# Inverse roots of a windowed-attention stage computed by column reductions, keys copied by VectorE, and a new order of the work

### Which function is being tuned?

```python
def _layer(x, wqkv, qs, ksc, wo, lg, lb, w1, b1, w2, b2):
    b, n, _ = x.shape
    h = shift_token(x)
    qkv = h @ wqkv
    q, k, v = jnp.split(qkv, 3, axis=-1)
    to_heads = lambda t: t.reshape(b, n, HEADS, DIM_HEAD).transpose(0, 2, 1, 3)
    q, k, v = (to_heads(q), to_heads(k), to_heads(v))
    q = l2norm(q) * qs
    k = l2norm(k) * ksc
    q, k = rotary_xpos(q, k)
    o = local_attention(q, k, v)
    o = o.transpose(0, 2, 1, 3).reshape(b, n, INNER)
    x = x + o @ wo
    h = shift_token(x)
    mu = h.mean(-1, keepdims=True)
    var = h.var(-1, keepdims=True)
    h = (h - mu) / jnp.sqrt(var + 1e-05) * lg + lb
    h = h @ w1 + b1
    a, g = jnp.split(h, 2, axis=-1)
    h = a * jax.nn.gelu(g, approximate=False)
    x = x + h @ w2 + b2
    return x
...
x = L0_attn_x
x = x + _L0_attn_ref(_layernorm(x, axis=-1), L0_attn_ln_gamma, ...)
x = x + _L0_ffn_ref(_layernorm(x, axis=-1), L0_ffn_wqkv, ...)
```

### What was edited?

The eight root steps now work on one buffer `root` of 8 columns for each value, and all but three of them are written as a reduction (maximum, product or sum) over neighbouring columns. The guess is still a tensor-scalar operation and the two reciprocals remain; the second reciprocal writes one value into four columns, so that a sum over five columns gives y + 4t, four times the earlier result. The constants of the rotary table and the MLP's gamma are divided by 4 for it. The floors (1e-24 and the epsilon) stand in a second column of `ss` and a third of `mv`, set once. The MLP's two values go through the same instructions as the 16 of a unit of a later round (18 columns), where there is such a unit; for the last pairs they are done alone. The copy of the transposed keys from PSUM moves from ScalarE to VectorE. The lists of all engines are in a new order, and the loop has 21 rounds instead of 22. The lists of SyncE, GpSimd, TensorE and ScalarE are left out below; VectorE's is whole.

```diff
-def root_step(dve, bufs, x, floor, plus, i):
-
-    arg, y, t = bufs
-    if i == 0:
-        return dve.tensor_scalar(arg, x, floor, plus, ALU.max, ALU.add)
+def root_step(dve, work, rn, i):
+
+
     if i == 1:
-        return dve.tensor_scalar(y.bitcast(I32), arg.bitcast(I32), -0.5, RSQRT_GUESS, ALU.mult, ALU.add)
-    if i == 2 or i == 5:
-        return dve.tensor_tensor(t, arg, y, ALU.mult)
-    if i == 3 or i == 6:
-        return dve.reciprocal(t, t)
+        return dve.tensor_scalar(work[:, :, 0].bitcast(I32), work[:, :, 1].bitcast(I32), -0.5, RSQRT_GUESS,
+                                 ALU.mult, ALU.add)
+    if i == 2:
+        return dve.tensor_reduce(work[:, :, 3], work[:, :, 0:2], AX.X, ALU.mult)
+    if i == 3:
+        return dve.reciprocal(work[:, :, 3], work[:, :, 3])
     if i == 4:
-        return dve.tensor_tensor(y, y, t, ALU.add)
-    return dve.scalar_tensor_tensor(y, y, 0.25, t, ALU.mult, ALU.add)
+        return dve.tensor_reduce(work[:, :, 2], work[:, :, 0:4:3], AX.X, ALU.add)
+    if i == 5:
+        return dve.tensor_reduce(work[:, :, 7], work[:, :, 1:3], AX.X, ALU.mult)
+    if i == 6:
+        return dve.reciprocal(work[:, :, 3:7], work[:, :, 7:8].broadcast_to([P, work.shape[1], 4]))
+    return dve.tensor_reduce(rn, work[:, :, 2:7], AX.X, ALU.add)
...
-    ss = sb("ss", [P, 2, 2 * FH])
-    rn_arg = sb("rn_arg", [P, 2 * FH])
-    rn = sb("rn", [P, 2, 2 * FH])
-    rn_t = sb("rn_t", [P, 2 * FH])
+    ss = sb("ss", [P, 2, 2 * FH, 2])
+    root = sb("root", [P, 2 * FH + NB, 8])
+    rn = sb("rn", [P, 2, 2 * FH + NB])
...
-    mv = sb("mv", [P, 2, NB, 2])
-    ln_arg = sb("ln_arg", [P, NB])
-    ln_r = sb("ln_r", [P, 2, NB])
-    ln_t = sb("ln_t", [P, NB])
+    mv = sb("mv", [P, 2, NB, 3])
...
+    def rooted_pair(n):
+
+        m = (n - 1) // NB - 2
+        return m if n % NB == 1 and 0 <= m < M else None
+
+    def root_steps(n):
+
+        return ROOT_STEPS * min(n, U) + sum(rooted_pair(i) is not None for i in range(min(n, U))) \
+            + ROOT_STEPS * sum(rooted_pair(i) is not None for i in range(U, n))
+
+    PAIRS = range(-1, 20)
...
+            for l in layers:
+
+                nc.gpsimd.tensor_scalar(l.gb[:, 0:1], l.gb[:, 0:1], 0.25, None, ALU.mult).then_inc(gamma_scaled, 1)
+            pool.wait_ge(gamma_scaled, DEPTH)
...
-            def take_keys(n):
-                if not 0 <= n < U:
-                    return
-                l, j, s = unit(n)
-                act.wait_ge(k_turned, n + 1)
-                both = kT[:, s].rearrange("p c a u k -> p c (a u k)").rearrange("p c (a k) -> p c a k", a=2)
-                nc.scalar.activation(both[:, :, :, j * W:(j + 1) * W],
-                                     k_ps[:].rearrange("p (c a k) -> p c a k", c=FPAIR, a=2), ACT.Copy)\
-                    .then_inc(kT_ready, 1)
...
+            nc.vector.memset(ss[:], 1e-24).then_inc(floors_set, 1)
+            nc.vector.memset(mv[:], EPS).then_inc(floors_set, 1)
...
+            def take_keys(n):
+                if not 0 <= n < U:
+                    return
+                l, j, s = unit(n)
+                dve.wait_ge(k_turned, n + 1)
+                both = kT[:, s].rearrange("p c a u k -> p c (a u k)").rearrange("p c (a k) -> p c a k", a=2)
+                nc.vector.tensor_copy(both[:, :, :, j * W:(j + 1) * W],
+                                     k_ps[:].rearrange("p (c a k) -> p c a k", c=FPAIR, a=2))\
+                    .then_inc(kT_ready, 1)
...
             def invert_norms(n, i):
                 if not 0 <= n < U:
                     return
-                if i:
-                    dve.wait_ge(rn_stepped, ROOT_STEPS * n + i)
-                else:
+                m = rooted_pair(n)
+                g = 2 * FH + NB if m is not None else 2 * FH
+                if i == 0:
                     dve.wait_ge(q_summed, n + 1)
                     dve.wait_ge(k_summed, n + 1)
-                if i == 1 and n >= 2:
+                    nc.vector.tensor_reduce(root[:, 0:2 * FH, 1], ss[:, n % 2], AX.X, ALU.max).then_inc(rn_stepped, 1)
+                    if m is not None:
+                        dve.wait_ge(stats_done, 2 * m + 2)
+                        nc.vector.tensor_reduce(root[:, 2 * FH:g, 1], mv[:, m % 2, :, 1:3], AX.X, ALU.add)\
+                            .then_inc(rn_stepped, 1)
+                    return
+                dve.wait_ge(rn_stepped, root_steps(n + 1) - ROOT_STEPS + i)
+                if i == ROOT_STEPS - 1 and n >= 2:
 
                     dve.wait_ge(q_scaled, n - 1)
-                root_step(nc.vector, (rn_arg[:], rn[:, n % 2, :], rn_t[:]), ss[:, n % 2, :], 1e-24, 0.0, i)\
-                    .then_inc(rn_stepped, 1)
+                root_step(nc.vector, root[:, 0:g, :], rn[:, n % 2, 0:g], i).then_inc(rn_stepped, 1)
+
+            def invert_deviations(m):
+                n = NB * (m + 2) + 1
+                if not 0 <= m < M or n < U:
+                    return
+                cols = slice(2 * FH, 2 * FH + NB)
+                dve.wait_ge(stats_done, 2 * m + 2)
+                nc.vector.tensor_reduce(root[:, cols, 1], mv[:, m % 2, :, 1:3], AX.X, ALU.add).then_inc(rn_stepped, 1)
+                for i in range(1, ROOT_STEPS):
+                    dve.wait_ge(rn_stepped, root_steps(n + 1) - ROOT_STEPS + i)
+                    root_step(nc.vector, root[:, cols, :], rn[:, n % 2, cols], i).then_inc(rn_stepped, 1)
...
-                    ins = nc.vector.bn_aggr(mv[:, r, i, :], stats[:, r, i, :])
+                    ins = nc.vector.bn_aggr(mv[:, r, i, 0:2], stats[:, r, i, :])
...
-            def invert_deviations(m, i):
-                if not 0 <= m < M:
-                    return
-                if i:
-                    dve.wait_ge(ln_stepped, ROOT_STEPS * m + i)
-                else:
-                    dve.wait_ge(stats_done, 2 * m + 2)
-                root_step(nc.vector, (ln_arg[:], ln_r[:, m % 2, :], ln_t[:]), mv[:, m % 2, :, 1], 0.0, EPS, i)\
-                    .then_inc(ln_stepped, 1)
...
-                sum_queries(2 * K - 2)
-                add_attention(2 * K - 5)
-                sum_keys(2 * K - 2)
-                invert_norms(2 * K - 2, 0)
-                scale_keys(2 * K - 3)
-                take_probs(2 * K - 4, 0)
+                take_keys(2 * K - 3)
+                invert_norms(2 * K - 2, 4)
                 gated(K - 4, 0)
-                invert_sums(2 * K - 4, 1)
-                split_tokens(2 * K - 1)
+                invert_norms(2 * K - 2, 5)
+                take_probs(2 * K - 4, 1)
+                gated(K - 4, 1)
+                invert_norms(2 * K - 2, 6)
                 statistics(K - 3)
-                invert_norms(2 * K - 2, 1)
-                invert_deviations(K - 3, 0)
-                gated(K - 4, 1)
+                invert_norms(2 * K - 2, 7)
+                sine_queries(2 * K - 1)
+                bias(2 * K - 3, 0)
+                sum_queries(2 * K - 1)
+                bias(2 * K - 3, 1)
                 gated(K - 4, 2)
-                invert_deviations(K - 3, 1)
-                bias(2 * K - 3, 0)
-                take_probs(2 * K - 4, 1)
-                invert_norms(2 * K - 2, 2)
-                invert_deviations(K - 3, 2)
-                for i in range(3, 8):
-                    invert_norms(2 * K - 2, i)
-                invert_deviations(K - 3, 3)
+                invert_sums(2 * K - 3, 0)
+                invert_deviations(K - 3)
                 scale_keys(2 * K - 2)
-                bias(2 * K - 3, 1)
-                invert_sums(2 * K - 3, 0)
-                sine_queries(2 * K - 1)
                 sine_keys(2 * K - 1)
-                invert_deviations(K - 3, 4)
+                sum_keys(2 * K - 1)
+                add_mlp(K - 4)
+                invert_norms(2 * K - 1, 0)
+                take_keys(2 * K - 2)
+                invert_norms(2 * K - 1, 1)
                 invert_sums(2 * K - 3, 1)
-                invert_deviations(K - 3, 5)
-                add_mlp(K - 4)
-                sum_queries(2 * K - 1)
-                sum_keys(2 * K - 1)
-                invert_deviations(K - 3, 6)
-                invert_norms(2 * K - 1, 0)
+                invert_norms(2 * K - 1, 2)
                 take_probs(2 * K - 3, 0)
+                invert_norms(2 * K - 1, 3)
                 split_tokens(2 * K)
+                invert_norms(2 * K - 1, 4)
                 bias(2 * K - 2, 0)
+                invert_norms(2 * K - 1, 5)
                 take_probs(2 * K - 3, 1)
-                invert_norms(2 * K - 1, 1)
-                invert_deviations(K - 3, 7)
-                for i in range(2, 4):
-                    invert_norms(2 * K - 1, i)
+                invert_norms(2 * K - 1, 6)
+                add_attention(2 * K - 4)
+                invert_norms(2 * K - 1, 7)
+                invert_sums(2 * K - 2, 0)
                 normalise(K - 3)
-                invert_norms(2 * K - 1, 4)
-                invert_sums(2 * K - 2, 0)
-                invert_norms(2 * K - 1, 5)
```

(104 more changed lines are left out.)

### Where does the old version spend its time?

The page is one execution under the profiler, slowest core; times in us unless marked ns, Lnnn a source line. Parts: engine busy times, 40 slices in busy tenths (PEclk is TensorE's granted clock), DMA queues, the critical chain, the costliest instruction groups (busy, mean ns, idle before and its releaser), DMA issues. The chain is left out here.

```text
span 494.2 us, 9510 instructions; the slowest of 8 cores (491.5 to 494.2 us)
## 1 busy us (share of the span) xinstructions
PE 423.0 (86%) x3032; PEld 263.9 (53%) x3032; DVE 351.7 (71%) x1217; ACT 324.5 (66%) x841; POOL 143.9 (29%) x131
## 2 busy tenths in 40 slices
PE   0999999999999999999994859679696969887765
PEld 0335544544455545544563537567575757676554
DVE  3266666566655575687728778998999998999642
ACT  2586866676676675777502458578787877787731
POOL 0000031000000000000004576776767675767400
PEclk9999999999999999999997578989999999898997
DMA  7102222111001110111000110202020202020110
GB/s 210 45 24 53 74 56 57 52 51 28 8 25 44 43 45 1 43 43 45 23 22 0 41 25 3 55 1 44 2 45 1 55 1 56 2 44 3 22 33 21
DMA packets 22017, 17.87 MB, mean 36 GB/s; under 512 B 11300, under 2 KB 16336, under 8 KB 21968
## 3 DMA queue, kind: packets, MB, share of 16 engines
q1 hardware_dynamic: 21968, 17.26, 13.6%
HBM read 11.94 MB, written 0.59 MB: 25 GB/s over the span
## 5 line engine op out<-in xcount | busy, mean ns | idle before, releaser
L409 ACT ACTIVATE prob<-biased,negmax 128x512 f32<-128x512 f32 x128 | 91.5, 715 | 46.3 <-DVE negmax L478 46.1
L478 DVE CUSTOM_DVE_ANT_0 biased<-sc_ps,dist 128x512 f32<-128x512 f32 x128 | 81.1, 687 | 36.5 <-PE sc_ps L238 36.5
L249 PEld LDWEIGHTS pt_ps<-ident,prob 128*128 128x128 f32 x512 | 57.0, 141 | 43.3 <-issue 22.3
L488 DVE COPY PT<-pt_ps 128x512 f32<-128x512 f32 x64 | 44.2, 691 | 49.9 <-PE pt_ps L249 49.8
L249 PE MATMUL pt_ps<-ident,prob 128*128 128x128 f32 x512 | 68.7, 277 | 1.3 <-ACT PT L417 1.3
L1182 ACT ACTIVATE w_prob<-w_biased,w_negmax 128x128 f32<-128x128 f32 x128 | 50.1, 395 | 23.7 <-DVE w_negmax L1279 23.6
L238 PE MATMUL sc_ps<-kT,qT 64*128 64x512 f32 x256 | 64.7, 617 | 0.0
L266 PE MATMUL o_ps<-PT,V 128*64 128x512 f32 x256 | 62.2, 605 | 0.0
L776 POOL MEMSET w_kT<- 128x512 f32 x1 | 0.5, 524 | 186.2 <-POOLq L170 186.2
L417 ACT ACTIVATE PT<-pt_ps 128x512 f32<-128x512 f32 x64 | 38.1, 595 | 22.0 <-PE pt_ps L249 21.9
L827 POOL TENSOR_TENSOR w_prob<-w_prob,w_rinv 128x512 f32<-128x512 f32 x32 | 33.3, 1040 | 21.9 <-DVE w_rinv L1288 21.0
(11 more groups left out here) (155 smaller groups left out, 908.2 us busy)
## 6 DMA issues: line engine op xcount, KB each, us to landing
Rs<-r_rows SPq DMA_DIRECT2D x32, 128.0 KB, 3.1
w_V_even<-w_V SPq DMA_DIRECT2D x28, 128.0 KB, 2.3
thirds<-in_L_ffn_wqkv_dram SPq DMA_DIRECT2D x6, 256.0 KB, 3.2
r_rows<-rinvT SPq DMA_DIRECT2D x64, 1.0 KB
l_rope<-in_c_rope_dram SPq DMA_DIRECT2D x2, 512.0 KB, 5.0
l_w<-in_L_ffn_w_dram SPq DMA_DIRECT2D x2, 341.0 KB
X<-in_x_dram SPq DMA_DIRECT2D x2, 256.0 KB, 3.2
wqkv<-in_L_attn_Wq_dram SPq DMA_DIRECT2D x1, 512.0 KB, 5.7
```

What stands on the lines that cost most here:

```text
L249: ins = nc.tensor.transpose(pt_ps[:, h, q * P:(q + 1) * P], prob[:, g % 2, NT * h + q, k * P:(k + 1) * P], ident[:])
L409: nc.scalar.activation(prob[:, g % 2, i, :], biased[:, n % BIASED, :], ACT.Exp, bias=negmax[:, n:n + 1], scale=-1.0, accum_out=sums[:, g, ...
L478: nc.vector.tensor_tensor_reduce(out=biased[:, n % BIASED, :], in0=sc_ps[:, n % SC_BANKS, :], in1=dist[:, c:c + S], scale=slope(head), sca ...
L488: nc.vector.tensor_copy(PT[:, 1, n % PTN, :], pt_ps[:, 1, :]).then_inc(pt_copied[1], 1)
```

### How long did it take before?

| what | before |
|---|---|
| time, median of 3 runs | 499.72 us (497.78 to 542.58) |
| the profiled execution, its own time | 496.03 us |
| the profiled execution, span of its slowest core | 494.2 us |
| busy share of the span: TensorE, VectorE, ScalarE, GpSimd | 86%, 71%, 66%, 29% |
| granted TensorE clock, mean of that core | 0.955 |
| the second stage, from about 265 us | VectorE is busy 57.03 us of the 60 us from 320 to 380 us |

### What was expected?

VectorE's own work was taken to set the round: 2.6 + 1.2 + 0.3 - 1.3 - 1.0 = 1.8 us a round, 14 us over about 8 rounds, plus perhaps 1 us for the drain, giving 485 us, range 474 to 499.

### Faster or slower?

New time over old: 0.9603, so faster.

The changed kernel takes 478.82 us (median of 4 runs, 477.44 to 480.35) against 498.49 us before (median of 3 runs, 497.78 to 499.72). The ratio is 0.9603, with a 95% interval of 0.9559 to 0.9646: 4.0% faster, about 20 us. In some runs, as in one of before at 542.58 us, the cores of one die show a lower granted clock and the time is some per cent longer; such runs are left out of every time and ratio from here on.

What follows compares the result with a forecast made beforehand.

Steps and rivals of the forecast that it cites:

- Two-input operations wait for GpSimd, column reductions don't: VectorE's root steps: two-input operations wait for SBUF access GpSimd holds, about 2.6 us a round; one-input column reductions should not.
- The gain of the root steps: VectorE's inverse-root steps, per round: 2.6 us of standing still plus 1.2 us saved, against 1.0 us for wider steps.
- smaller excesses and vanished steps: VectorE's root steps: smaller excesses and eight separate 128x2 steps vanishing into wider ones save an estimated 1.2 us a round.
- wider steps: VectorE's reciprocals of 18x4 instead of 16 and its reductions: 1.0 us a round more for two units.
- The key copies: Two copies of transposed keys added to VectorE at about 0.65 us each, costing 1.3 us a round.
- What leaves VectorE should leave the time.: Middle of second stage: VectorE, busy 23.06 of about 24.1 us, sets the round, so work removed from it shortens the time.
- better interleaving: Order of dependent steps on VectorE: saves an estimated 0.3 us a round.
- Eight rounds: Second stage: the net gain of 1.8 us a round counts over about 8 rounds, giving 14 us.
- The other side: Stalls move to other two-input VectorE operations, new order adds waits, copies cost 1.3 us a round: about 510 us.
- One drain round less: End of the loop: one drain round less may give 1 us.

### Why was the prediction right, and where its sum was off?

The prediction said 485 us, range 474 to 499, faster by over 2% with a chance of 0.62. The kernel took 478.8 us, 4.0% less.

**The main cause.** The small steps that compute the inverse roots stood still beside GpSimd, and the change took most of that away: they took 7.9 us of VectorE's time in a round (one pass of the loop, two units) before and 4.0 us after. With the steps written with two inputs again, and nothing else changed, the kernel took 493.0 us, 14.2 us more, and a sum of 16 values took 1141 ns in place of 181. But it needed the new order to become time: the column reductions alone in the old order gave 499.3 us, nothing. In the new order VectorE is idle for 0.2 to 0.35 us of a round, in the old one for 1.3 us, and for 2.1 us once its steps were made shorter. Put in one after the other, the parts are worth this: the new order takes the kernel from 498.5 to 492.6 us, merging the MLP's roots into the others to 483.7, the column reductions to 478.4, and the key copies on VectorE leave it at 478.8.

**Two-input operations wait for GpSimd, column reductions don't.** This was read from one sum of 128x2 values (the prediction calls it a product) that took 1.15 us and ended with a GpSimd operation, and for these two forms it held: a product or sum of two columns took at most 201 ns where the two-input form, at the same place, took 1.14 us on average. The Trainium skill states the rule on the page "SBUF — State Buffer", section "Who interferes with whom": a VectorE instruction with two SBUF inputs contends with a GpSimd one that reads SBUF, and `tensor_reduce` never does on trn2. The traces agree, by those numbers. But the number of inputs is not the whole of it, and here the prediction read its rows wrongly: 3.9 of the 13.1 us that it counted as two-input operations standing still belong to the step that applies the floor, a tensor-scalar operation with a single tensor as input, which took 554 ns on average. The guess is another, and took 453 ns. Written as a reduction, the floor took 173 ns, so the gain came all the same.

**The gain of the root steps.** It was put at 2.6 us of standing still, 1.2 us of smaller excesses and vanished steps, less 1.0 us for wider steps, net 2.8 us a round. Measured net: 3.9 us, from 7.9 to 4.0. The term for small excesses and vanished steps was too low; with the other two as they stand it would have had to be 2.3 us. The 128x2 steps of the deviations took 1.2 us a round even without the one that stood still, and they went into instructions that run anyway. And the guess, still a tensor-scalar operation, went from 453 to about 160 ns, since in its new places it hardly met GpSimd, 0.6 us a round; with two-input steps in the new order it took 148 to 169 ns as well, so this part is the order's. The merging was tested by itself, in a kernel with the new order, two-input steps and the key copies on ScalarE: undoing it took the time from 483.7 to 492.6 us, since one sum of two values stood still for 1.3 us in each round. The wider reciprocals cost what was said: 543 ns for 64 values against 257 for 16 is 6.0 ns a value, where 6.6 had been taken.

**The key copies.** They were put at 1.3 us a round against the gain. They take 684 ns each, 1.4 us a round of VectorE, but cost no time: with the copies back on ScalarE the kernel took 478.4 us, the same. VectorE was then idle for 1.0 us a round. What held the round at 21.5 us there, by the trace, is a chain from VectorE through TensorE, ScalarE and the DMA that shifts the tokens, back to VectorE, 42.6 us for about two rounds; that is a reading and was not tested. With two-input steps the same copies did cost time (493.0 against 483.7 us), since there VectorE was busy for nearly the whole round, 23.7 of 24.0 us.

**"What leaves VectorE should leave the time."** This step held in the new order and failed in the old one. The prediction did not separate the two: it took 0.3 us a round for better interleaving, while a round of the changed kernel has 1.0 us less of idle time. The new order by itself took 492.6 us against 498.5, with VectorE as busy as before (23.3 us a round) and idle for 0.7 us instead of 1.3. A round lost 3.1 us (24.6 to 21.5) where 1.8 us were forecast: 2.0 us of it VectorE's busy time (3.9 less for the roots, 0.3 less for the keys' scaling, 1.4 more for the copies, 0.8 more for the normalisation) and 1.0 us its idle time. The idle time is the larger part of what the forecast lacked in a round, and why 485 was too high by 6 us.

**Eight rounds.** That the number came so near is in part luck. The sum took the gain of a round eight times, but the spans of the two traces differ by 17.4 us, which is 5.6 rounds of 3.1 us: the rounds in which the stage fills and drains gain less. Eight rounds at the measured 3.1 us would have given about 474 us, and 5.6 rounds at the forecast 1.8 us about 489. One term was too low, the other too high.

**The other side.** The fear that the standing still moves to other operations came true in the old order: with the reductions alone the scaling of the keys went from 800 to 1016 ns, 0.4 us a round, and the guess from 453 to 522 ns. In the new order the normalisation of the MLP's input went from 300 to 706 ns an instruction, 0.8 us a round, but it takes 705 ns with the two-input steps as well, so its new place in the order did that and not what the steps set free. The changed kernel never came near the 510 us that were named. The old order with the reductions and one piece moved did, at 507.6 us: TensorE's wait for the scaled probabilities had got longer. One drain round less was put at 1 us, and this step failed: the calls for the last pair stand in the same round in both kernels, the rounds behind it hold only stores, and the last 42 us are as long as they were.

The parts do not add: the reductions are worth 14.2 us with the key copies on VectorE, 5.3 us with them on ScalarE, and none in the old order.

### What carries over to other kernels?

A tiny VectorE operation that takes 1 us where its neighbours take 0.16 us is a wait inside the instruction; look for a GpSimd operation that ends at the same moment, then write the operation with one input (a product or sum over neighbouring columns of one buffer) or merge it into one that runs anyway. The freed time counts only if the engine's list lets the round follow it: compare the round's length with the busy time of the busiest engine before and after, and expect to set the order anew. When parts of a change share one limit, measure each both with and without the others, as their worth depends on what is left to wait for.

### What did the runs show of the hardware that was not expected?

- The standing still of a two-input operation does not shrink with its size: a sum of 2 values took 1298 ns and one of 16 took 1141 ns on average in two kernels with two-input steps, both about the length of one GpSimd operation (1.04 to 1.28 us).
- A tensor-scalar operation with one SBUF tensor as input stands still too: the normalisation of 128x128 values took 706 ns on average against 300 (single ones 337 to 1067 ns), and the floor on 128x16 values 554 ns. The section "Who interferes with whom" of the Trainium skill's page "SBUF — State Buffer" counts `tensor_scalar` among the operations that can take the shared ports in a 2-port mode, and the trace agrees, by these 706 ns.
- With less work on VectorE came a slower TensorE: with the reductions alone in the old order, the granted clock from 320 to 440 us was 0.90 to 0.93 on the eight cores, where it had been 0.96 to 0.99. The Trainium skill, page "TensorE: Matmul & The Clock Gate", Part 1, says that the clock is set by how busy the engine has lately been; the trace agrees in that the slow matmuls (1.06 us for four that take 0.66 later) came behind 2.8 us of idle time.
- A reciprocal costs about 6 ns a value on each partition: 257 ns for 16, 543 for 64 and 592 for 72.
